# Softmax weights divided by their sums before the aggregation, border nodes merged inside the projection, and two sum banks in the drain

### What does this kernel compute?

```python
message = (x @ w_src + b_src)[src] + (x @ w_dst)[dst]
message = message * edge_weight * radial_mlp(edge_attr)
message = message @ w_sep + b_sep                  # per head: 16 for alpha, 16 for value
score   = einsum(smooth_leaky_relu(alpha), alpha_dot)      # (edges, 8)
m = segment_max(score, dst)
e = exp(score - m[dst])
s = segment_sum(e, dst)
att = e / (s[dst] + 1e-16)
out = segment_sum(value * att, dst) @ w_proj + b_proj
x = layernorm(x + out)
```

### What was edited?

In each superblock the segment sum of the exponentials is found by two more scans on the same rows, and the exponentials are divided by it there; the weights that are turned back are then final within their group. `acc` and the slots of the border nodes lose their second half, and the eight matmuls per group that summed the weights go. The lag grows from 18 to 20 groups. In the steps without messages the sums alternate between two PSUM banks. At the end the merged border nodes are not written back into `acc`: what they differ by is projected, split into three bf16 parts, and added into the projection of every block by one-hot matrices that are made on VectorE during the drain.

```diff
-HOLD, LAG = 17, 18
+HOLD, LAG = 19, 20
...
-            superblock(1, 0, GPS, True, 0, 0, LAG - GPS, 6)
+            superblock(1, 0, GPS, True, 0, 0, LAG - GPS, 7)
...
+        def sum_bank(x, j):
+            return 5 if x or j == 0 else 0
...
-            write_back(pool, nc.gpsimd.tensor_copy, WB_ACT + WB_DVE, WB_ACT + WB_DVE + WB_POOL)
...
-            def agg_of(g, j, place):
+            def agg_of(g, j, bank, shared):
                 pe.wait_ge(s_v, g + 1)
-                wait_past(pe, s_accd, g)
+                wait_past(pe, s_accd, g if shared else g - 1)
                 for t in range(TPG):
-                    mm(ps[:, 5, 0:WIN], wval[:, j, t * P:t * P + P], onehot[:, j, t, :], start=t == 0, stop=t == TPG - 1)
-                for t in range(TPG):
-                    last = mm(ps[0:H, 5, WIN:2 * WIN], p_edge[:, t, place, :], onehot[:, j, t, :],
-                              start=t == 0, stop=t == TPG - 1)
+                    last = mm(ps[:, bank, 0:WIN], wval[:, j, t * P:t * P + P], onehot[:, j, t, :], start=t == 0, stop=t == TPG - 1)
                 last.then_inc(s_agg, 1)
...
             def project(c):
-                pe.wait_ge(s_o, units_for(c))
                 if c > 1:
                     pe.wait_ge(s_ysum, NCH + c - 1)
                 for i in range(CB):
                     o, b = 2048 + c % 2 * 1024 + i * P, (c * CB + i) * P
-                    last = mm(psflat[:, o:o + P], o_all[:, b:b + P], w_proj[:], start=True, stop=True)
+                    mm(psflat[:, o:o + P], acc[:, b:b + P], w_proj[:], start=True, stop=False)
+                    for n in range(6):
+                        last = mm(psflat[:, o:o + P], place_hot[:, n % 2, b:b + P], f_parts[:, n // 2, n % 2 * C:n % 2 * C + C], start=False, stop=n == 5)
                 last.then_inc(s_pr, 1)
...
+            def shares_of(b):
+                dve.wait_ge(s_exp, b + 1)
+                V.tensor_tensor_scan(fwd[:], keep_edge[:], p_row[:], 0.0, ALU.mult, ALU.add).then_inc(s_sm, 1)
+                dve.wait_ge(s_sm, b * 8 + 5)
+                V.tensor_tensor_scan(seg_max[:, ::-1], neg_edge[:, GE:0:-1], fwd[:, ::-1], -BIG, ALU.add, ALU.max).then_inc(s_sm, 1)
...
+            def inverse_of(b, half):
+                part = slice(half * (GE // 2), (half + 1) * (GE // 2))
+                V.reciprocal(fwd[:, part], seg_max[:, part]).then_inc(s_sm, 1)
+                if half:
+                    dve.wait_ge(s_sm, b * 8 + 8)
+                    tt(p_row[:], p_row[:], fwd[:], ALU.mult).then_inc(s_share, 1)
+
+            def place_firsts(n):
+                ts(place_hot[:, n % 2, n // 2 * CC:(n // 2 + 1) * CC], place_iota[:], first_at[:, n % 2, n // 2:n // 2 + 1], None, ALU.is_equal).then_inc(s_placed, 1)
...
+                if sm == 3:
+                    shares_of(b - 1)
+                if sm in (4, 5):
+                    inverse_of(b - 1, sm - 4)
                 if sep:
                     dve.wait_ge(s_pre, g)
                     wait_past(dve, s_sc, g - 2)
                     stt(act_a[:, 1 - j, :], tanh[:, 1 - j, :], 1.5, pre[:, 1 - j, :], ALU.add, ALU.mult).then_inc(s_u, 1)
...
-            write_back(dve, V.tensor_copy, WB_ACT, WB_ACT + WB_DVE)
...
-            def weigh5(u):
-                dve.wait_ge(s_spread, u + 1)
-                tt(o_all[:, u * DP:u * DP + DP], ps[:, u % 4, 0:DP], acc[:, 0, u * DP:u * DP + DP], ALU.mult).then_inc(s_o, 1)
+            tt(e_first, e_first, s_f, ALU.mult)
+            tt(e_chain, e_chain, k_chain[:], ALU.mult)
+            chain(tt(e_last, e_last, w_first, ALU.mult))
...
+            V.tensor_tensor_scan(weight, e_chain, m_lt, 0.0, ALU.mult, ALU.add)
+            chain(V.tensor_tensor_scan(value, e_chain, m_f, 0.0, ALU.mult, ALU.add))
+            chain(V.reciprocal(weight, weight))
+            chain(tt(value, value, weight, ALU.mult))
+            chain(tt(value, value, slot_prev[:], ALU.subtract))
+            tt(firsts[:, 0:NG], value, k_not[:], ALU.mult).then_inc(s_firsts, 1)
```

More of the change, by code:

```diff
@@ L48 @@
 HALF = NP // (NG // 2)
-DP = NP * 8 // P
 BIG = 1.0e30
@@ L60 @@
 assert DG * TPG == DT and BT * SPAN <= 512
-assert HOLD == LAG - 1 and LAG % 2 == 0 and 4 <= LAG - GPS < 6
+assert HOLD == LAG - 1 and LAG % 2 == 0 and LAG - GPS == 6
 assert NSB * GPS == NG and NCH * CB == NB and DEG_STEPS * DEG_T == NT and DEG_STEPS % (2 * NCH) == 0 and HALF * (NG // 2) == NP and C % HALF == 0
-assert (WB_ACT + WB_DVE + WB_POOL) * WB == NG and DP * P == NP * 8
+assert P < NG <= 2 * P and CC <= 2048 and LAG == 2 * NCH + 6
 def build(nc, a, out):
@@ L92, in build @@
             counts = sbuf("counts", [P, NB, BT, SPAN], bf16, st)
-        acc = sbuf("acc", [P, 2, NW], f32)
-        g_nodes = acc[:, 1, 0:NP].rearrange("p (b c) -> p b c", c=C)
+        acc = sbuf("acc", [P, NW], f32)
+        with ExitStack() as st:
+            g_nodes = sbuf("g_nodes", [P, NB, C], f32, st)
+        place_hot = sbuf("place_hot", [P, 2, NP], bf16)
         x1_nodes = sbuf("x1_nodes", [P, NB, C], f32)
@@ L200, in build @@
                 out_c = sbuf("out_c", [P, 2, CB, C], f32, st5)
-                mx_rows = sbuf("mx_rows", [GPS * H, 2, NSB, GPS], f32, st5)
-                mrg = [sbuf(f"merge_{n}", [P, NG], f32, st5) for n in range(8)]
-                mrg2 = sbuf("mrg2", [P, 2, NG], f32, st5)
+                mx_rows = sbuf("mx_rows", [GPS * H, 4, NSB, GPS], f32, st5)
+                mrg = [sbuf(f"merge_{n}", [P, NG], f32, st5) for n in range(10)]
                 totals = sbuf("totals", [P, 2, NG], f32, st5)
-                den_p = sbuf("den_p", [P, 4, DP], f32, st5)
-                r_parts = sbuf("r_parts", [P, 3, DP], bf16, st5)
+                firsts = sbuf("firsts", [P, 2 * P], f32, st5)
+                f_rest = sbuf("f_rest", [P, 2 * C], f32, st5)
+                f_parts = sbuf("f_parts", [P, 3, 2 * C], bf16, st5)
         with ExitStack() as st:
@@ L261, in build @@
         s_v, s_agg, s_accd = sem("s_weighted"), sem("s_aggregated"), sem("s_accumulated")
[L262 to L266, removed]
+        s_seg, s_shift, s_exp, s_share, s_back = (sem(n) for n in (
+            "s_segment_rows", "s_shifted", "s_exp", "s_shares", "s_shares_turned"))
+        s_mx, s_mxe, s_me, s_firsts, s_fp, s_fparts, s_placed = (sem(n) for n in (
+            "s_max_product", "s_merge_shift", "s_merge_exp", "s_first_nodes", "s_first_nodes_projected", "s_first_nodes_parts", "s_places"))
+        s_pr, s_y, s_out = sem("s_projected"), sem("s_y_ready"), sem("s_out_stored")
         s_sm, s_maxes = sem("s_softmax_steps"), sem("s_group_maxima_kept")
@@ L280, in build @@
         s_slot, s_part = sem("s_slot_seen_free"), sem("s_part_steps")
-        s_norm, s_ln3, s_ysum, s_hi, s_mid, s_mdr, s_packed, s_inv, s_spread, s_totals = (sem(n) for n in (
-            "s_norm_steps", "s_ln_scales", "s_y_summed", "s_md_high_part", "s_md_middle_part", "s_md_rest", "s_weights_packed",
-            "s_weights_inverted", "s_weights_spread", "s_totals_ready"))
+        s_norm, s_ln3, s_ysum, s_hi, s_mid, s_mdr = (sem(n) for n in (
+            "s_norm_steps", "s_ln_scales", "s_y_summed", "s_md_high_part", "s_md_middle_part", "s_md_rest"))
         s_v_own, s_p_own = sem("s_vector_own"), sem("s_pool_own")
@@ L351, in wait_past @@
                 eng.wait_ge(sem_, n)
[L353 to L358, removed]
         def extra_windows(eng):
@@ L551, in _ @@
         def _(pool):
-            for m in (w1_bd, w2_bd, a_rows, ident, marks, sel):
-                nc.gpsimd.memset(m[:], 0.0)
-            for m in (h_to_hv, hv_to_h):
+            for m in (w1_bd, w2_bd, a_rows, marks, ident):
                 last = nc.gpsimd.memset(m[:], 0.0)
@@ L851, in step4 @@
                     last.then_inc(s_back, 1)
+                if val:
+                    agg_of(g - LAG, j, sum_bank(x, j), x or k == 0)
             pe.wait_ge(s_zero, 1)
@@ L857, in weighted_again @@
             def weighted_again(n, k, g):
-                pe.wait_ge(s_w2_rows, n * 32 + 32)
+                pe.wait_ge(s_w2_rows, n * 16 + 16)
                 pe.wait_ge(s_w2_hot, n + 1)
                 for t in range(TPG):
-                    mm(ps[:, 5, 0:WIN], gath[:, 0, t, :], onehot[:, 0, t, :], start=t == 0, stop=t == TPG - 1)
-                for t in range(TPG):
-                    last = mm(ps[0:H, 5, WIN:2 * WIN], wide_wts[:, t, :], onehot[:, 0, t, :], start=t == 0, stop=t == TPG - 1)
+                    last = mm(ps[:, 5, 0:WIN], gath[:, 0, t, :], onehot[:, 0, t, :], start=t == 0, stop=t == TPG - 1)
                 last.then_inc(s_w2_sum, 1)
@@ L868, in _ @@
             pe.wait_ge(s_mxr, 1)
+            for n in range(4):
+                last = mm(ps[:, n // 2, n % 2 * NG:(n % 2 + 1) * NG], head_rows[:], mx_rows[:, n].rearrange("p b g -> p (b g)"), start=True, stop=True)
+            last.then_inc(s_mx, 1)
+            pe.wait_ge(s_firsts, 1)
             for n in range(2):
[L870 to L884, removed]
```

(118 more changed lines are left out.)

89 lines of the change are left out of this document (36 added, 53 removed).

### Where does the old version spend its time?

The page is one execution under the profiler, slowest core; times in us unless marked ns, Lnnn a source line. Parts: engine busy times, 40 slices in busy tenths (PEclk is TensorE's granted clock), DMA queues, the critical chain, the costliest instruction groups (busy, mean ns, idle before and its releaser), DMA issues.

```text
span 2227.6 us, 46697 instructions
## 1 busy us (share of the span) xinstructions
PE 1843.3 (83%) x13052; PEld 1391.3 (62%) x13052; DVE 1177.1 (53%) x2820; ACT 830.4 (37%) x1993; POOL 1446.6 (65%) x1514
## 2 busy tenths in 40 slices
PE   4578989899899999865788889889899898998704
PEld 3466767667677767663466666667666666676603
DVE  8954343444444342454555655556556655565237
ACT  0154343433434342342344444434444444444123
POOL 1077777777777777247777777777777777775010
PEclk9968989999999989677999999989999999999557
DMA  3256666666666666436555556555555555554001
GB/s 92 74 157 199 196 184 198 192 198 196 199 198 199 194 197 198 109 111 171 161 160 159 164 152 167 159 150 167 160 158 166 158 164 161 153 166 113 1 3 59
DMA packets 246674, 343.11 MB, mean 154 GB/s; under 512 B 67868, under 2 KB 120028, under 8 KB 246428
## 3 DMA queue, kind: packets, MB, share of 16 engines
q1 hardware_dynamic: 201628, 248.32, 36.3%
q0 software_dynamic: 44800, 91.84, 17.7%
HBM read 273.91 MB, written 65.88 MB: 153 GB/s over the span
## 4 chain that ended last, share of the span: by engine, by line
PE 39%; POOL 24%; issue 13%; DVE 10%; DMA 5%; DVEq 3%; ACT 2%; POOLq 1%; SPq 1%; ACTq 0%
POOL gath L581 24%; PE psum L740 6%; PE psum L701 5%; PE psum L723 5%; PE psum L826 3%; PE psum L715 3%; PE psum L710 3%; PE psum L819 2%; PE psum L811 2%; PE psum L814 2%; DMA ea_row<-in_ea_row 2%; DVEq L1226 2%; PE psum L828 1%; DVE lo_hot L1088 1%; PE psum L805 1%
## 5 line engine op out<-in xcount | busy, mean ns | idle before, releaser
L581 POOL DMA_INDIRECT gath<-ms_tab,src_i x784 | 793.4, 1012 | 239.5 <-issue 235.5
L581 POOL DMA_INDIRECT gath<-g_tab,src_i x616 | 600.5, 975 | 297.1 <-issue 179.4
L1030 ACT ACTIVATE pre<-psum,b_alpha 128x512 f32<-128x512 f32 x196 | 134.7, 687 | 516.9 <-PE psum L811 516.9
L814 PEld LDWEIGHTS psum<-w_value,msg 128*128 128x128 f32 x1568 | 213.3, 197 | 101.3 <-issue 101.3
L1217 DVE SCALAR_TENSOR_TENSOR mrad<-psum,b,ea_row 128x512 f32<-128x512 f32 x196 | 147.0, 750 | 229.0 <-PE psum L701 202.5
L1422 DVE SCALAR_TENSOR_TENSOR act_a<-tanh,pre 128x512 f32<-128x512 f32 x196 | 135.7, 692 | 237.8 <-ACT tanh L1031 235.7
L819 PE MATMUL psum<-act_a,a_rows 128*112 128x512 f32 x392 | 214.1, 629 | 22.5 <-DVE act_a L1422 22.3
L826 PE MATMUL psum<-onehot,wval 128*128 128x42 f32 x1568 | 206.6, 284 | 11.9 <-ACT acc L1023 9.1
L826 PEld LDWEIGHTS psum<-onehot,wval 128*128 128x128 f32 x1568 | 202.9, 202 | 15.4 <-issue 11.5
L811 PE MATMUL psum<-msg,w_alpha 128*128 128x512 f32 x392 | 212.5, 625 | 0.0
L814 PE MATMUL psum<-w_value,msg 128*128 128x128 f32 x1568 | 212.2, 280 | 0.0
(11 more groups left out here) (240 smaller groups left out, 2782.8 us busy)
## 6 DMA issues: line engine op xcount, KB each, us to landing
dst_row<-in_dst_row SPq DMA_DIRECT2D x198, 256.0 KB
ea_row<-in_ea_row SPq DMA_DIRECT2D x196, 256.0 KB
rad_tab<-mrad SPq DMA_DIRECT2D x196, 256.0 KB
mrad<-rad_tab SPq DMA_DIRECT2D x196, 256.0 KB
attr<-in_attrT SPq DMA_DIRECT2D x196, 64.0 KB
gath<-ms_tab,src_i POOLq DMA_INDIRECT x784
gath<-g_tab,src_i POOLq DMA_INDIRECT x616
md_win<-md_tab SPq DMA_DIRECT2D x196, 31.5 KB
```

Of the source, the lines that this page charges most:

```text
L581: pool.indirect_dma_start(gath[:, n % R, t, :], None, tab, bass.IndirectOffsetOnAxis(src_i[:, at:at + 1], 0)).then_inc(sems[n % R], 16)
L814: last = mm(ps[:, 3, t * P:t * P + P], msg[:, j, t * P:t * P + P], w_value[:], start=True, stop=True)
L1030: af(pre[:, 1 - j, :], ps[:, 2, :], ACT.Identity, bias=b_alpha[:])
```

### How long did it take before?

| | before |
|---|---|
| device time, median of 3 | 2228.9 us |
| the profiled execution's own time | 2229.27 us |
| its span in the trace | 2227.6 us |
| TensorE matmuls busy | 1843.3 us (83%) |
| VectorE busy | 1177.1 us (53%) |
| ScalarE busy | 830.4 us (37%) |
| GpSimd busy | 1446.6 us (65%) |
| mean granted TensorE clock | 0.899 |

### Did it help?

The edit saved 2.2% of the run time.

The kernel takes 2179.18 us (median of 4, 2176.76 to 2180.90) against 2227.94 us before (4 runs, 2225.90 to 2232.15): a ratio of 0.9778, 95% interval 0.976 to 0.9795. The span of the profiled execution is 2179.2 us against 2227.6 us, 48.4 us less.

A forecast was written before the change was run, and what follows sets the result against it. GpSimd's gathers were taken to pace the edge loop, about 5.24 us a group, so the gain lies behind it: 2228.9 - 53 (tail) - 12 (drain) + 1 gives about 2165 us, range 2146 to 2194.

The forecast's parts named there:

- The tail: Behind the edge loop: merge, write-back, packing and spreading of denominators, less a new merge of 21 us, save about 53 us.
- The drain: Last 14 groups: two banks bring spacing from 3.21 to about 1.95 us; about 12 us saved after a longer softmax chain.
- The projections: Last stretch, 44 us: loses VectorE's weighing, gains 42 bf16 matmuls per chunk of seven blocks; 44 to 46 us expected again.
- The edge loop, the step that failed: Edge loop: fewer TensorE matmuls and added VectorE work are both off GpSimd's path, buffers covering about 10 us; zero change.
- The rival of the forecast: Edge loop: scans and reciprocals stall TensorE, its clock halves, buffers empty; 13 superblocks lose over 5 us each, about 2235 us; slower 0.05.

### Why was the prediction right, and where it was wrong?

The kernel became 49 us faster (2227.94 to 2179.18 us, ratio 0.9778), and the main cause is the write-back that went: with its loops alone left out, the old kernel fell from 2228.42 to 2184.81 us (ratio 0.9821), about 40 us (34 to 45 by the interval). With the packing and the spreading of the denominators gone too, the time from the start of the merge to the first projection fell from 73.5 to 18.7 us in the traces.

- *The tail.* I forecast that merge, write-back, packing and spreading would shrink by about 53 us. They shrank by 54.8 us. In the trace without the write-back the same stretch is 40.3 us shorter than before; the rest is the packing and the spreading, less what the new merge costs more.
- *The drain.* I forecast 1.95 us from one group to the next instead of 3.21 us, and 12 us saved. It was 1.70 to 1.78 us and 14.3 us. With the sums forced back into one bank the spacing was 2.51 us and the drain 9.7 us longer. With the denominator matmuls alone taken out of the old kernel the spacing was 2.55 us, the drain 8.9 us shorter and the kernel 8 us faster (ratio 0.9965). So the banks and the going of these matmuls carry about the same, 9 to 10 us each, and some 4 us of it are lost again; two more groups are left for the drain by the longer lag, and the softmax chain is longer, but which of them costs this was not isolated.
- *The projections.* Forty-two bf16 matmuls per chunk of seven blocks were to fit under VectorE's part, for 44 to 46 us. It was 44.4 us in both traces.
- *The start.* I had not looked there. The matrix that spread the denominators was cleared by GpSimd in 1.81 us and filled in 2.87 us, and a cast of VectorE, which waits for rows that GpSimd makes after the clearing, took 2.95 us instead of 0.29 us beside the filling. In the new kernel this matrix is gone; its cast begins 1.97 us earlier and is 2.66 us shorter, and the first gather starts 4.4 us earlier.
- *The edge loop, the step that failed:* "Neither is on the path there, as four gather buffers cover stalls of about 10 us. I count zero." The step said that the added work of VectorE in the loop costs nothing. The loop became 27 us longer (1032.0 to 1059.0 us), more than the 14 us by which the forecast of 2165 us fell short. The step asked only whether GpSimd would wait for a buffer. It did not: its idle time is the same (239.5 and 239.3 us). But the gathers themselves grew from 793.4 to 820.2 us, and as they are the pace of the loop, this counts in full. VectorE's new reciprocals are the main cause: added alone to the old kernel they made the gathers 15.7 us and the kernel 14 us longer; with the two reciprocals left out of the new kernel they took 798.7 us. In the traces 17.3 of the 26.8 us lie in the two steps of each superblock that hold a reciprocal. What matters is not that VectorE is busy, but that the next instruction follows without a break while a gather is still running: with a wait of VectorE for its own result behind the first reciprocal, and one behind the product of the second, the same work left the gathers at 799.7 us and the kernel at 2158.36 us. That the lighter TensorE part had brought VectorE's instructions closer together was the rival; with the denominator matmuls alone taken out the gathers took 789.5 us, not more.
- *The rival of the forecast,* TensorE's clock falling after stalls until the buffers run empty, did not come: the granted clock between 1200 and 2000 us was 0.95 to 0.96 in each 200 us after, 0.95 to 0.99 before, and GpSimd waited 1.5 us for TensorE in the whole loop.
- *Luck.* That the time came out only 14 us off is in part luck. The start, the drain, the tail and small differences elsewhere gave some 12 us more than forecast and took back almost half of what the loop cost; without them the kernel would have ended near the upper end of the stated range, 2194 us.

About 6 us of the gathers' growth stay in the kernel with the two breaks (799.7 against 793.4 us). Some of it lies in the step of the added scans (7.3 us above 0.956 us a gather, against 5.9 us before); with only the write-back left out of the old kernel, which leaves its loop as it was, the gathers took 787.9 us, so a part of this size can also be scatter. What the rest is stays open.

The Trainium skill, in SBUF — State Buffer, section "Who interferes with whom", says that GpSimd's SBUF ports are VectorE's second pair, that against a VectorE instruction in a mode that uses both ports whoever issues first has the pair for the whole instruction and the other fully blocks, and that a VectorE instruction with at most one SBUF input, outside these modes, does not contend. The trace agrees for the reciprocal, which has one: gathers that ran only beside one took 0.95 or 0.96 us. The cast at the start, which ended 0.15 us after GpSimd's instruction, is in line with the blocking, if it ran in such a mode, which no run here shows. The gathers of the loop were held across three instructions that follow one another, longer than any one of them took (1.90 us against 0.32 to 0.68 us), and not where a break of 0.03 us lay before them. Which of these instructions holds the port, and that it is the port at all, no run here shows.

### What carries over to other kernels?

Where GpSimd's gathers set the pace, price a change on VectorE by what it does to a gather's duration, not only by GpSimd's waits: compare mean ns and idle time of the gather rows separately. Where a long VectorE instruction is followed at once by others, a gather that is still running can be held by them; a wait of VectorE for its own result at two such places cost nothing here and gave back 18 us (ratio 0.9696 instead of 0.9778). A stretch in which TensorE stands idle and the other engines are busy for a quarter of the time, as the 40.9 us of the write-back's copies were, gave back its full length when it went (about 40 us).

### What did the runs show of the hardware that was not expected?

- A gather that is still running when VectorE goes from a reciprocal to a product of two SBUF tiles without a break can be held, up to 2.61 us instead of 0.96 us, and ends with a later instruction of the run, not with the run: in the old kernel with reciprocals added, all 19 gathers that were so caught took 1.70 to 2.35 us. A break of 0.03 us at that place lets it finish: in the kernel with the two breaks, all eleven caught there took 0.95 or 0.96 us.
- Gathers that began during a VectorE instruction with one of its two inputs in PSUM were not held: 156 of them in the kernel before, 0.5 us above 0.956 us each in sum, against 27.9 us for the 118 that began during one with two inputs in SBUF.
- VectorE was slow beside GpSimd too: a cast took 2.95 us instead of 0.29 us beside a GpSimd select of 2.87 us.
- The reciprocal of 112x256 fp32 took 1.73 to 1.75 us, the scan of 112x512 1.20 to 1.27 us.
- From 2100 us of the kernel after to the merge at 2116.09 us TensorE's granted clock was 0.50 (1.2 GHz) throughout, while it was busy with value sums for 15.59 of 16.09 us. In the projections right behind the merge a pair of fp32 passes took 0.74 us up to 2139.49 us and 0.44 us from 2140.51 us on, as the granted clock rose from 0.50 to 1.00 at 2140.3 us.
